# Parts stored once, loads in two sets of seven per batch, keys' stage on pairs of batches

**Profile.** How to read it: one execution, slowest core, us unless ns; L and a number is a source line. 1 busy time by engine, 2 the same in 40 slices (tenths; PEclk the granted TensorE clock), 3 DMA queues, 4 the chain that set the end, 5 groups by cost and what they waited for, 6 DMA issues and landing times. The chain is left out here.

```text
span 2400.5 us, 58412 instructions
## 1 busy us (share of the span) xinstructions
PE 1779.3 (74%) x18220; PEld 1165.8 (49%) x18220; DVE 1604.3 (67%) x3058; ACT 1335.4 (56%) x2447; POOL 791.3 (33%) x1492
## 2 busy tenths in 40 slices
PE   4749999995579688888854299366599999851897
PEld 2424444443457455555534288233244444451786
DVE  7549999987946477777743033599699999753232
ACT  3538888883323376777621044277588888820343
POOL 5510000002423355555536354233100000046354
PEclk9559999998955599999965599678799999955999
DMA  6863333322434422222202466466422222132441
GB/s 187 265 179 112 104 112 101 112 83 78 132 103 138 127 79 79 76 78 79 65 27 86 143 218 217 110 193 200 142 83 80 79 81 80 43 122 77 134 122 53
DMA packets 350459, 274.98 MB, mean 115 GB/s; under 512 B 86707, under 2 KB 299599, under 8 KB 350336
## 3 DMA queue, kind: packets, MB, share of 16 engines
q1 hardware_dynamic: 339008, 248.40, 34.7%
q0 software_dynamic: 11328, 25.04, 3.0%
HBM read 142.03 MB, written 132.47 MB: 114 GB/s over the span
## 5 line engine op out<-in xcount | busy, mean ns | idle before, releaser
L976 DVE TENSOR_REDUCE plain_neg<-plain_max 128x4 f32<-128x1024 f32 x512 | 607.6, 1220 | 86.2 <-PE plain_max L766 83.8
L1085 ACT ACTIVATE plain_prob<-plain_exp 128x1024 f32<-128x1024 f32 x512 | 510.2, 1023 | 51.4 <-PE plain_exp L855 45.4
L976 DVE TENSOR_REDUCE causal_neg<-causal_max 128x6 f32<-128x768 f32 x256 | 238.9, 955 | 92.5 <-PE causal_max L773 91.2
L868 PE MATMUL plain_exp<-plain_prob,plain_vst 128*9 128x256 f32 x4096 | 271.4, 383 | 31.0 <-ACT plain_prob L1085 30.9
L1046 POOL TENSOR_TENSOR plain_msp<-plain_neg,plain_nil 128x16 bf16<-128x16 f32 x128 | 28.2, 220 | 706.3 <-DVE plain_neg L976 706.3
L766 PE MATMUL plain_max<-kept_kst,kept_qst 48*128 48x256 bf16 x2048 | 193.1, 278 | 87.9 <-DVE plain_neg L976 49.2
L1085 ACT ACTIVATE causal_prob<-causal_exp 128x768 f32<-128x768 f32 x256 | 197.0, 809 | 68.6 <-PE causal_exp L855 66.5
L855 PE MATMUL plain_exp<-kept_qst,kept_kst 50*128 50x256 bf16 x2048 | 200.5, 274 | 1.7 <-ACT plain_prob L1085 0.5
L1055 POOL TENSOR_SCALAR_AFFINE_SELECT causal_prob<-causal_prob 128x512 f32<-128x512 f32 x256 | 162.4, 634 | 0.0
L868 PEld LDWEIGHTS plain_exp<-plain_prob,plain_vst 128*9 128x9 f32 x4096 | 87.0, 90 | 145.6 <-ACT plain_prob L1085 64.7
L766 PEld LDWEIGHTS plain_max<-kept_kst,kept_qst 48*128 48x128 bf16 x2048 | 77.6, 95 | 146.1 <-DVE plain_neg L976 75.6
(11 more groups left out here) (306 smaller groups left out, 3895.8 us busy)
## 6 DMA issues: line engine op xcount, KB each, us to landing
kept_qst<-qk_stacks SPq DMA_DIRECT2D x384, 96.0 KB, 2.4
kept_kst<-qk_stacks SPq DMA_DIRECT2D x384, 96.0 KB, 2.3
e_wx<-w_experts SPq DMA_DIRECT2D x35, 514.5 KB, 4.1
slots<-plain_empty SPq DMA_DIRECT2D x16, 645.0 KB, 3.3
e_tok<-slots SPq DMA_DIRECT2D x40, 258.0 KB, 2.8
plain_vst<-v_rows SPq DMA_DIRECT2D x128, 72.0 KB, 2.4
e_tok<-places SPq DMA_DIRECT2D x35, 258.0 KB, 2.9
qk_stacks<-plain_parts SPq DMA_DIRECT2D x64, 128.0 KB
```

The costliest lines, as they stand in the source:

```text
L868: i = nc.tensor.matmul(place[32 * g:32 * g + VW, q0:T], vst[:, k, kt, h, :], prob[:, h // 2, h % 2, T * kt:T * kt + T - q0], start=kt == 0 ...
L976: nc.vector.tensor_reduce(neg[:, k % 2, :, :, p].rearrange("p t x -> p x t"), scores, AX.X, ALU.max, negate=True).then_inc(s_read, 1)
L1085: nc.scalar.activation(prob[:, p, :, 0:SW], exp_ring[EXP_AT[p]][:, :, 0:SW], ACT.Exp, scale=SCALE)\
```

**Timings so far.**

| what | value |
|---|---|
| median of 3 runs (lowest, highest) | 2403.57 us (2401.45, 2403.6) |
| profiled execution: own time, span | 2402.34 us, 2400.5 us |
| busy, share of the span: PE, DVE, ACT, POOL | 74%, 67%, 56%, 33% |
| DMA, mean over the span | 115 GB/s |
| plain projection: first store issued, last store issued | 31.55 us, 146.2 us |
| keys' projection: first store issued, first load of the causal attention | 681.25 us, 808.0 us |
| DVE busy in 600 to 640 us (queries), in 1560 to 1600 us (cosine) | 40.00, 39.13 of 40 us |
| stores per batch, plain and cosine: parts, values | 5 issues 768 KB, 1 issue 144 KB |
| loads per unit in attention | 4 of 96 KB and 1 of 72 KB |
| SyncE's pairs of max-row transfers in the first attention, starts | 174.18, 179.79, 185.84 us |
| issue of one stack load on SyncE, with its gap (at 150 to 160 us) | about 0.47 us |

**Task.**

```python
# layer 0, first attention; xn = layernorm(x)
q = einsum('bhtd,hde->bhte', heads(xn), w_att_val); k = heads(xn); v = heads(xn @ wv_w.T + wv_b)
x = x + softmax(q @ k.T / sqrt(8)) @ v @ out_w.T + out_b
# layer 0, second attention (causal), latent of 64
h = rmsnorm(layernorm(x)); latent = layernorm(h @ Wdkv.T, ln_g, ln_b)
q, k, v = rope(h @ Wq.T), rope(latent @ Wuk.T), latent @ Wuv.T
y = h + causal_softmax(q @ k.T / sqrt(8)) @ v @ Wo.T
# ... mixture of 4 experts; then layer 1: attention with cosine-normalised q, k, bias bproj; mixture of 8 experts
```

**Modification.** DRAM holds six rows per feature: q's high, middle, low, then k's low, middle, high. A projection stores a batch's parts with one transfer (and its values with one). Attention repeats the parts when it loads: per batch (two units) two sets of seven transfers, six pieces of 96, 64 or 32 KB and the values; a set covers both units for one half of the rows. Before the first max rows three batches (six sets) are loaded. In the keys' stage two batches are turned into the two column halves of the PE array and multiplied from the two row halves; the weights are loaded twice, four normalized buffers are kept, and there is a second PSUM buffer for values. The output bias is added to the residual in the attention stages, no longer in the projections.

```diff
-        xn = sb("xn", [P, 2, TT, W])
+        XN = 4 if keys else 2
+        xn = sb("xn", [P, XN, TT, W])
...
-            x_turned = sb("xT", [W, 2, T])
-            xT = [x_turned[:, u % 2, :] for u in range(RING)]
+            x_turned = sb("xT", [P, 2, T])
+            xT = [x_turned[W * (u % 2):W * (u % 2) + W, u // 2, :] if keys else x_turned[:, u % 2, :] for u in range(RING)]
...
-        parts = sb("parts", [P, RING, NQ, 3, T], bf16)
+        parts = sb("parts", [P, RING, 3 * NQ, T], bf16)
...
+        def part(u, i):
+
+            if keys:
+                return parts[:, u, 2 - i:3 - i, :]
+            return parts[:, u, i:6 - i:5 - 2 * i, :] if NQ == 2 else parts[:, u, i:i + 1, :]
...
-        Q_COPIES = ((0, 3, 0, True), (3, 2, 1, True))
-        COPIES = (Q_COPIES + ((5, 1, 2, False),) if queries else
-                  ((6, 3, 0, False), (9, 2, 0, False), (11, 1, 0, False)) if keys else
-                  Q_COPIES + ((5, 4, 2, False), (9, 2, 3, False), (11, 1, 3, False)))
-        STORES = len(COPIES) + has_v
+        FIRST_PART = 3 if keys else 0
+        STORES = 1 + has_v
...
+            for r in (slice(0, W), slice(W, P)):
+                loads += [(wq[r, :], w["wkT"]), (wq2[r, :], w["wkrT"]), (wv[r, :], w["wvT0"]),
+                          (gain[r, :], w["lg"]), (shift[r, :], w["lb"])]
...
-                all_parts = parts[:, u, :, :, :].rearrange("p n k t -> p (n k) t")
-                for row, count, part, repeated in COPIES:
-                    dst = m.qk_dram[bass.ds(b, 1), row:row + count, :, :, :, :]\
-                        .rearrange("o r d x p t -> (o d x p) r t")
-                    some = (all_parts[:, part:part + 1, :].broadcast_to([P, count, T]) if repeated else
-                            all_parts[:, part:part + count, :])
-                    sp.dma_start(dst, some).then_inc(stored[u], 16)
+                dst = m.qk_dram[bass.ds(b, 1), FIRST_PART:FIRST_PART + 3 * NQ, :, :, :, :]\
+                    .rearrange("o r d x p t -> (o d x p) r t")
+                sp.dma_start(dst, parts[:, u, :, :]).then_inc(stored[u], 16)
...
-            def add_bias(j, u):
-
-                pool.wait_ge(normed, (j * RING + u) * TT + TT)
-                two = m.x[:, bass.ds(j * (RING * TT) + u * TT, TT), :]
-                bias = (m.out_bias if plain else m.proj_bias)[:, :]
-                nc.gpsimd.tensor_tensor(two, two, bias.unsqueeze(1).broadcast_to([P, TT, D]), ALU.add)
...
-                if past(b - 1):
-                    dve.wait_ge(turned, b - 1)
+                if past(b - XN + 1):
+                    dve.wait_ge(turned, b - XN + 1)
...
-            normalize(0, 0)
-            normalize(0, 1)
+            for u in range(XN):
+                normalize(0, u)
 
             def step(j, u):
-                run(normalize, j, u, 2)
+                run(normalize, j, u, XN)
...
+            def turn_pair(j, u):
+                b = j * RING + u
+                pe.wait_ge(normed, b * TT + 2 * TT)
+                if past(b - 2):
+                    pe.wait_ge(x_ready, b - 2)
+                for t in range(TT):
+                    for h in range(2):
+                        i = nc.tensor.matmul(turn[u // 2][W * h:W * h + W, t * P:(t + 1) * P], xn[:, u + h, t, :],
+                                             m.ident[:, :], start=True, stop=True)
+                i.then_inc(turned, 2)
+
+            if keys:
+                turn_pair(0, 0)
+            else:
+                turns(0, 0)
             pe.wait_ge(weights_in, 16 * N_LOADS)
+
+            def product_pair(j, u):
+                b = j * RING + u
+                pe.wait_ge(x_ready, b + 2)
+                if past(b):
+                    pe.wait_ge(multiplied, b * 2)
+                for wx, out in ((wq, pq), (wq2, pq2)):
+                    for h in range(2):
+                        i = nc.tensor.matmul(out[h][:, 0:T], wx[W * h:W * h + W, :], xT[u + h], start=True, stop=True)
+                i.then_inc(q_ready, 2)
+                if past(b):
+                    pe.wait_ge(v_taken, b)
+                for t in range(TT):
+                    for h in range(2):
+                        i = nc.tensor.matmul(pv[h][:, t * D:(t + 1) * D], xT[u + h][:, t * P:(t + 1) * P],
+                                             wv[W * h:W * h + W, :], start=True, stop=True)
+                i.then_inc(v_ready, 2)
...
+                if keys:
+                    if u % 2 == 0:
+                        run(turn_pair, j, u, 2)
+                        run(product_pair, j, u, 0)
+                    return
...
+            def take_pair(j, u):
+
+                b = j * RING + u
+                act.wait_ge(turned, b + 2)
+                if past(b - 2):
+                    act.wait_ge(v_ready, b - 2)
+                nc.scalar.activation(x_turned[:, u // 2, :], turn[u // 2][:, 0:T], ACT.Identity, scale=gain[:, :],
+                                     bias=shift[:, :]).then_inc(x_ready, 2)
...
+        PIECES = ((qst, 0, 0, 3), (qst, 0, 3, 2), (qst, 0, 5, 1), (kst, 3, 0, 3), (kst, 4, 3, 2), (kst, 5, 5, 1))
+        STACK_DMAS, MROW_DMAS = 2 * len(PIECES) + 2, 2
...
-            def load(j, k):
-
-                b, p0 = j * BATCHES + k // 2, UP * (k % 2)
-                for x in range(2):
-                    for st, r0 in ((qst, 0), (kst, 6)):
-                        rows = m.qk_dram[bass.ds(b, 1), r0:r0 + 6, :, x, p0:p0 + UP, :]\
-                            .rearrange("o r d p t -> (o r d) p t")
-                        sp.dma_start(st[HALF * x:HALF * x + ROWS, k, :, :], rows).then_inc(stack_in[k], 16)
-                h0 = (H // 2) * (k % 2)
+            def load(j, k, x):
+
+                b, g = j * BATCHES + k // 2, k // 2
+                for st, part, row, count in PIECES:
+                    src = m.qk_dram[bass.ds(b, 1), part:part + count, :, x, :, :].rearrange("o r d p t -> (o r d) (p t)")
+                    r0 = HALF * x + row * HD
+                    sp.dma_start(st[r0:r0 + count * HD, k:k + 2, :, :].rearrange("c k p t -> c (k p t)"), src)\
+                        .then_inc(stack_in[g], 16)
+                h0 = (H // 2) * x
                 v = m.v_dram[bass.ds(b, 1), :, :, h0 * VW:(h0 + H // 2) * VW].rearrange("o p t c -> (o p) t c")
-                sp.dma_start(vst[:, k, :, :, :].rearrange("p t h c -> p t (h c)"), v).then_inc(stack_in[k], 16)
+                sp.dma_start(vst[:, k + x, :, :, :].rearrange("p t h c -> p t (h c)"), v).then_inc(stack_in[g], 16)
...
-            for k in range(LEAD):
-                load(0, k)
+            for k in range(0, 6, 2):
+                load(0, k, 0)
+                load(0, k, 1)
             bring_max(0, 0)
 
             def step(j, k):
                 s = j * RING + k
                 if has_unit(j, k, 1):
                     bring_max(j + (k + 1) // RING, (k + 1) % RING)
-                if has_unit(j, k, LEAD):
-                    if past(s - 2):
-                        sp.wait_ge(pv_done, s * 2 - 4)
-                    load(j + (k + LEAD) // RING, (k + LEAD) % RING)
+                if k % 2 and has_unit(j, k, 5):
+                    if past(s - 1):
+                        sp.wait_ge(pv_done, s * 2 - 2)
+                    load(j + (k + 5) // RING, (k + 5) % RING, 0)
+                if k % 2 == 0 and past(s) and has_unit(j, k, 4):
+                    load(j + (k + 4) // RING, (k + 4) % RING, 1)
...
+                if bias is not None:
+                    dve.wait_ge(biased, b + 1)
...
+            def add_bias(j, k):
+                x = resid[:, bass.ds((j * BATCHES + k // 2) * TT, TT), :]
+                nc.gpsimd.tensor_tensor(x, x, bias[:, :].unsqueeze(1).broadcast_to([P, TT, D]), ALU.add).then_inc(biased, 1)
+
             def step(j, k):
                 if has_unit(j, k, 1):
                     split(j + (k + 1) // RING, (k + 1) % RING)
+                if bias is not None and k % 2 == 0 and has_unit(j, k, 0):
+                    add_bias(j, k)
...
-        m.qk_dram = dram("qk_stacks", (B, 12, HD, 2, PAIRS, T), bf16)
+        m.qk_dram = dram("qk_stacks", (B, 6, HD, 2, PAIRS, T), bf16)
```

More of the change, by code:

```diff
@@ L187, in project @@
         stored = [sem(f"stored{u}") for u in range(RING)]
-        Q_COPIES = ((0, 3, 0, True), (3, 2, 1, True))
-        COPIES = (Q_COPIES + ((5, 1, 2, False),) if queries else
-                  ((6, 3, 0, False), (9, 2, 0, False), (11, 1, 0, False)) if keys else
-                  Q_COPIES + ((5, 4, 2, False), (9, 2, 3, False), (11, 1, 3, False)))
-        STORES = len(COPIES) + has_v
+        FIRST_PART = 3 if keys else 0
+        STORES = 1 + has_v
         ordered = sem("ordered")
         if plain or rope:
-            wq = sb("wq", [W, D])
+            wq = sb("wq", [P, D])
         if plain or keys:
-            wv = sb("wv", [W, D])
-            pv = ps("pv", [P, 512])
+            wv = sb("wv", [P, D])
+            pv = [ps(f"pv{u}", [P, 512]) for u in range(2 if keys else 1)]
         if plain:
@@ L220, in project @@
```

(65 more changed lines are left out.)

**Outcome.** The kernel now needs 2.8% less time.

The kernel takes 2334.41 us (median of 3 runs, 2334.01 to 2336.71) against 2403.57 us: ratio 0.9718, 95% interval 0.9696 to 0.974. The span of the profiled execution fell from 2400.5 to 2334.7 us.

| stage (from its first transfer to the next stage's) | before, us | after, us | difference |
|---|---|---|---|
| plain projection | 125.4 | 95.0 | -30.5 |
| first attention | 408.2 | 415.2 | +7.0 |
| queries' projection | 113.0 | 112.9 | 0.0 |
| keys' projection | 138.0 | 97.3 | -40.7 |
| causal attention | 416.8 | 420.5 | +3.7 |

A forecast was written before the change was run, and what follows sets the result against it. Store waits bounded the plain projection, PE the keys', VectorE the other two. 2403.6 - 27 (plain) - 28 (keys) - 8 (store tails) + 3 (weight loads) + 24 (attention starts) = 2367.6 us; predicted 2367, range 2340 to 2392.

The forecast's parts named there:

- the length of the keys' stage's loop of products and multiplications: Keys' projection: products, both multiplications with the work between, products again, estimated 5 to 6.2 us per pair of batches.
- the conclusion that a stage bound by VectorE would not change: Queries' and cosine projections: bound by VectorE, so only shorter store tails help, within 8 us for all stages together.
- Keys' stage, forecast 28 us: Keys' projection: pairing halves TensorE's time per batch, from 3.83 us per batch to 2.5 to 3.1; 28 us saved.
- 3 for weight loads: Five more weight loads were to cost 3 us.
- halves of the PE array overlap: Keys' projection: eight bf16 matmuls on halves of the rows took 0.82 us, so halves overlap and pairing works.
- Cosine stage, forecast no more than a share of 8 us for shorter ends: Cosine projection: bound by VectorE, gaining only from shorter store tails, given 8 us over all stages together.
- Plain stage, forecast 27 us: First projection: the wait for stores goes, each batch falls from 3.53 us to 2.7; 32 batches save 27 us.
- The wait for stores: First projection: VectorE's 1.4 us wait per batch goes, as stores shrink from 912 to 528 KB and six issues to two.
- TensorE then bounds at 2.5 to 2.7 us per batch at the low clock: First projection: with the store wait gone, PE bounds at about 2.5 us per batch; 2.7 was taken.
- Attention starts, forecast 24 us lost: Three attention stages: 42 load issues, not 25, precede the first max rows, about 8 us more each; 24 us lost.
- The strongest way to the other side: Attention: fuller SyncE brings max rows 0.3 us late in each of 192 units, 58 us, giving 2425 us; slower 0.08.
- the 8 us given to shorter ends: All stages together: shorter store tails were to save 8 us.

**Why the prediction was wrong.**

The direction was right and the gain too small: 36 us forecast, 69 us measured (65.8 us in the spans of the profiled executions). Nearly all of the gain has three causes. Pairing batches in the keys' stage, with the buffers for it, is worth 39.4 us: with that part alone undone the stage went from 97.3 back to 136.7 us and the kernel from 2334.4 to 2376.6 us. One transfer for a batch's parts in place of five is worth 24.3 us in the plain projection: with the stores cut into five again, at unchanged bytes, that stage went from 95.0 to 119.3 us. GpSimd's bias addition, moved out of the cosine projection, is worth 10.3 us: put back, the stage went from 153.3 to 163.6 us. Against them stand 17.3 us that the three attention stages lost. Two steps of the forecast failed above all: the length of the keys' stage's loop of products and multiplications, 5.9 us per pair of batches where about 4.9 were measured, and the conclusion that a stage bound by VectorE would not change, where the cosine stage gained 11.6 us.

**Keys' stage, forecast 28 us less 3 for weight loads, measured 40.7: right mechanism, mis-sized term.** This is the largest part of the miss, 15.7 us. The forecast took from eight bf16 instructions in 0.82 us that halves of the PE array overlap; half of those eight were only 128 columns wide, so the row was thin evidence, but the step holds for f32: at the low clock the first product of two batches, four instructions, took 1.23 us after the change, as the two instructions of one batch's did before (1.22 us). Before, then after:

```profile
747.97 1.22 PE L472 MATMUL keys_pq<-keys_xT,keys_wq 64*128 64x256 f32 x2
```

```profile
672.36 1.23 PE L471 MATMUL keys_pq<-keys_xT,keys_wq 64*128 64x256 f32 x4
```

The 3 us for more weight loads came as forecast: the time outside the stores rose from 15.4 to 18.4 us. The loop of products, multiplications and products again was there too. Its length was the term that failed: the forecast gave it 5 to 6.2 us per pair, and its 28 us stand for about 5.9. From the first to the last store the stage fell from 122.6 to 78.8 us, 4.9 us per pair on average. In the middle of the stage, 668.82 to 726.23 us, eleven pairs took 5.2 us each, and the last, with nothing left to normalize, down to 3.5 us.

Two things made the loop shorter than 5.9 us. First, VectorE's part, from the first multiplication of a pair at 674.48 us to the end of the second batch's at 677.5 us, took 3.0 us; the durations of its instructions add up to 3.5 us. They follow each other faster than they last:

```profile
716.13 0.41 DVE L353 TENSOR_TENSOR keys_a<-keys_pq,keys_cos 128x256 f32<-128x256 f32 x1
...
716.46 0.41 DVE L354 TENSOR_TENSOR keys_a<-keys_pqr,keys_sin 128x256 f32<-128x256 f32 x1
...
716.79 0.41 DVE L412 TENSOR_TENSOR keys_rest<-keys_qk,keys_parts 128x256 f32<-128x256 f32 x1
```

These lines of the kernel after start every 0.33 us and overlap at their ends. How the forecast came to 5 to 6.2 us is not on record; that it added durations fits, since both ends lie about 0.5 us above what follows. Second, TensorE's clock changed within the stage, and 5.9 us lies near the low clock's end. Where both products ran at it (1.23 us for the first), VectorE waited about 1 us for them and a pair mostly took 5.6 to 5.7 us; where they ran at the high clock (0.70 us), VectorE did not wait and a pair took 4.5 us. The granted clock was 0.63 on average over 680 to 720 us.

**Cosine stage, forecast no more than a share of 8 us for shorter ends, measured 11.6: a step was missing.** "Bound by VectorE" was right, with 39 us of 40 busy, and from it the forecast concluded that nothing there would change, since VectorE's work was the same. But the length of VectorE's instructions was not a constant: its normalization took 923 ns beside GpSimd's addition and 726 ns without it. A busy engine was taken for one that works at its own pace. The Trainium skill, in "SBUF — State Buffer", section "Who interferes with whom", says that GpSimd shares a port pair with VectorE, that VectorE's tensor_scalar, which the normalization is, can need this pair, and that the later of two instructions that need it is blocked until the other is done; the trace fits this in that two normalizations took 1.76 us with the addition beside the second and 1.38 us without it. The shorter ends themselves gave nothing that can be seen in the two stages bound by VectorE: the queries' stage changed by 0.0 us, and the cosine stage with the addition put back came to within 1.3 us of before.

**Plain stage, forecast 27 us, measured 30.5: nearly right, for a wrong reason.** The wait for stores, 24.3 us in 60 us, did go. The forecast named fewer bytes and fewer issues as what would end it, without choosing, and set the wait beside a DMA share of 0.86, which points to bytes. The runs choose the issues. With the bytes of before, but in two transfers of parts per batch, the stage took 99.9 us and the queues carried 352 GB/s; with half the parts' bytes, in five transfers, it took 119.3 us at 160 GB/s. The stores came late because SyncE issued them late: six issues of 3.0 us altogether in a period of 3.5 us, and no wait of its own. The timeline of SyncE said so before the change. The 6.2 us between 119.3 us and the 125.4 us of before go with the bytes and the moved addition together, which no run of this stage separates. The next step, that TensorE then bounds at 2.5 to 2.7 us per batch at the low clock, was wrong: a batch took 2.57 us with TensorE 15.7 us of 20 busy at a granted clock of 0.84 and VectorE 18.2 us. That 2.57 lies so near to 2.7 is luck. The Trainium skill, in "Perfetto Trace Analysis", section "What 'DMA-bound' means", counts an issuing engine whose track is solid with transfers as a bound of its own, beside the DMA engines; the run with the stores cut into five agrees, with SyncE issuing 2.8 to 2.9 us of every 3.2 to 3.6 and the DMA engines 0.52 busy.

**Attention starts, forecast 24 us lost, measured 17.3: right mechanism, term too large.** The forecast said that TensorE's second scores would wait for max rows issued behind 42 loads in place of 25, 8 us later per stage. The wait is there: the second scores began 6.3, 4.7 and 6.2 us later after their stage's first transfer than before, 17.2 us together, which is the whole loss. What was mis-sized is the 8 us, which fits 17 more loads at the 0.47 us of a load before. In the first attention the 42 loads were issued every 0.434 us, the 25 of before every 0.53 us (in the causal attention every 0.58 us, with one load of 1.87 us among them), so the max rows of the three attentions went out only 5.1, 4.2 and 5.5 us later. In the first attention that is 18.6 us after the stage's first transfer, before 13.6 us. Fewer loads ahead would not win all of this back: the first scores, which need both sets of a batch, begin 9.2 us after that transfer, before 4.7, and so the max rows themselves were ready only at 16.8 us, before 12.3.

**The strongest way to the other side, max rows 0.3 us late in each unit, did not come.** The loss of each attention stage is at its start: the pairs of max-row transfers later on keep their spacing (37.69, 43.74 and 49.51 us after the first attention's start, so some 6 us apart, as before).

Sum of the misses: 15.7 in the keys' stage, 11.6 in the cosine stage, 6.7 at the starts and 3.5 in the plain stage, less the 8 us given to shorter ends, which had no stage of their own: 29.5 us, the difference between 36 and 65.8 us to within 0.3.

**What to carry to other kernels.**

When an engine waits for a transfer, look at the issuing queue's timeline before the DMA share: if it issues nearly back to back and waits for nothing, merge transfers; the bytes mattered little here (5.0 us for twice the parts' bytes, with the queues at 352 GB/s). When a stage is bound by an engine that shares something with a second one, compare the same instruction's mean duration between stages: an instruction that is longer in one of them names the neighbour to move away. And size a chain on one engine by the distances between the starts of its instructions, not by their durations.

**What the runs showed of the hardware.**

The DMA share of the window rows is not a share of a ceiling: in the plain stage 0.86 went with 264 GB/s before, and with fewer, larger transfers to DRAM the same stage showed 1.14 and 352 GB/s. In the plain stage of the kernel after, a new overlap appeared: VectorE's subtraction, 681 ns before, takes about 1.3 us beside GpSimd's (GpSimd's rises from 1153 to about 1270 ns). In the steady part VectorE is thereby busy nine tenths; it waits only for ScalarE's next copy. By the timeline the pace is a loop of that subtraction (1.3 us) and two copies on ScalarE (0.63 and 0.61 us), nearly all of the 2.57 us of a batch; no run tried to shorten it:

```profile
60.00:80.00 20.00, 15.70 (x64) 9.59 (x63) 18.20 (x40) 12.99 (x32) 9.69 (x9) 0.84 0.66 207
...
72.19 1.28 POOL L300 TENSOR_TENSOR plain_parts<-plain_rest,plain_parts 128x512 bf16<-128x512 f32 x1 [1.29 <-ACT plain_parts L624]
...
72.75 1.26 DVE L412 TENSOR_TENSOR plain_rest<-plain_qk,plain_parts 128x512 f32<-128x512 f32 x1 [0.30 <-ACT plain_parts L620]
```

The granted TensorE clock in that stage was 0.50 before and in the run with the stores cut (125.4 and 119.3 us), 0.84 in the steady part after (95.0 us), and 1.00 with the parts stored twice (99.9 us). The stage's length did not follow it, and TensorE had idle time in all four: it was busy between 13.1 and 15.7 us of 20.
